# The last sequence's output projection in the bank of k, ahead of another result's turn, and products with rests placed last

## The diff under test

The output projection of sequence-layer 31 writes `p_key` in place of `p_v` and moves from the start of step 33 to the end of step 32 on TensorE, ahead of the turn of result 30; its addition to x moves on VectorE to a place ahead of the addition of result 30. In all 32 sequence-layers the output projection makes its eight products without rests of o first and waits for the rests only before the last four; the product with `w2` is ordered likewise, six and three. A load of ScalarE's Exp table in the last step is left out, and so is one wait for result 30.

```diff
+    def out_bank(b):
+        return p_key if isinstance(b, int) and b == STEPS - 1 else p_v
...
             gelu(s - 2, layer, 2)
-            act.preload_act_table_set(EXP_TABLES)
+            if there(s - 1):
+                act.preload_act_table_set(EXP_TABLES)
...
             after_step(dve, h2_turned, b - 1)
-            nc.vector.tensor_tensor(h2[0:WIN, 0:SEQ], p_v[0:WIN, :], xT[0:WIN, columns(b, layer)], ALU.add)
-            nc.vector.tensor_tensor(h2[WIN:P, 1:SEQ + 1], p_v[WIN:P, :], xT[WIN:P, columns(b, layer, 1)], ALU.add).then_inc(h2_ready, 1)
+            if out_bank(b) is p_key:
+                after_step(dve, ffn_done, b - 1)
+            nc.vector.tensor_tensor(h2[0:WIN, 0:SEQ], out_bank(b)[0:WIN, :], xT[0:WIN, columns(b, layer)], ALU.add)
+            nc.vector.tensor_tensor(h2[WIN:P, 1:SEQ + 1], out_bank(b)[WIN:P, :], xT[WIN:P, columns(b, layer, 1)], ALU.add).then_inc(h2_ready, 1)
...
         def step(s, layer):                      # VectorE
-            add_to_x(s - 2, layer)
+            if out_bank(s - 2) is p_v:
+                add_to_x(s - 2, layer)
...
             weighed_mean(s, 0, 0)
+            if out_bank(s - 1) is p_key:
+                add_to_x(s - 1, layer)
             add_result(s - 2, layer)
...
-        def project_out(b, layer, pairs):
+        def project_out(b, layer):
...
-            if 0 in pairs:
-                after_tile(pe, o_lo_ready, b, TILES - 1)
-            for c in pairs:
-                nc.tensor.matmul(p_v[:, :], w["wo_lo"][:, layer, c, :], oT_hi[:, c, :], start=(c == 0), stop=False)
-                nc.tensor.matmul(p_v[:, :], w["wo_hi"][:, layer, c, :], oT_lo[:, c, :], start=False, stop=False)
-                last = nc.tensor.matmul(p_v[:, :], w["wo_hi"][:, layer, c, :], oT_hi[:, c, :], start=False, stop=(c == PAIRS - 1))
-            if PAIRS - 1 in pairs:
-                last.then_inc(wo_done, 1)
+            dst = out_bank(b)
+            if dst is p_key:
+                after_tile(pe, rot_done[1], b, TILES - 1)
+            after_tile(pe, o_hi_ready, b, TILES - 1)
+            for c in range(PAIRS):
+                nc.tensor.matmul(dst[:, :], w["wo_lo"][:, layer, c, :], oT_hi[:, c, :], start=(c == 0), stop=False)
+                nc.tensor.matmul(dst[:, :], w["wo_hi"][:, layer, c, :], oT_hi[:, c, :], start=False, stop=False)
+            after_tile(pe, o_lo_ready, b, TILES - 1)
+            for c in range(PAIRS):
+                last = nc.tensor.matmul(dst[:, :], w["wo_hi"][:, layer, c, :], oT_lo[:, c, :], start=False, stop=(c == PAIRS - 1))
+            last.then_inc(wo_done, 1)
...
         def weigh_hidden(b, layer):
...
             for j in range(HB):
                 r = slice(0, HROWS[j])
+                after_step(pe, gated_hi_ready[j], b)
+                nc.tensor.matmul(p_v[:, :], w["w2_lo"][r, layer, j, :], gated_hi[j][r], start=(j == 0), stop=False)
+                nc.tensor.matmul(p_v[:, :], w["w2_hi"][r, layer, j, :], gated_hi[j][r], start=False, stop=False)
+            for j in range(HB):
+                r = slice(0, HROWS[j])
                 after_step(pe, gated_lo_ready[j], b)
-                nc.tensor.matmul(p_v[:, :], w["w2_hi"][r, layer, j, :], gated_lo[j][r], start=(j == 0), stop=False)
-                nc.tensor.matmul(p_v[:, :], w["w2_lo"][r, layer, j, :], gated_hi[j][r], start=False, stop=False)
-                last = nc.tensor.matmul(p_v[:, :], w["w2_hi"][r, layer, j, :], gated_hi[j][r], start=False, stop=(j == HB - 1))
+                last = nc.tensor.matmul(p_v[:, :], w["w2_hi"][r, layer, j, :], gated_lo[j][r], start=False, stop=(j == HB - 1))
...
         def step(s, layer):                      # TensorE
             scores(s - 1, 1)
             after_tile(pe, kT_ready, s - 1, 1)
             weigh(s - 1, 0, 1)
-            if layer_of(s - 3, layer) == 1:
+            if layer_of(s - 3, layer) == 1 and there(s - 1):
                 after_second(pe, result_ready, s - 3)
...
-            project_out(s - 2, layer, (0,))
-            project_out(s - 2, layer, (1, 2, 3))
+            if out_bank(s - 2) is p_v:
+                project_out(s - 2, layer)
...
+            if out_bank(s - 1) is p_key:
+                project_out(s - 1, layer)
             turn_x2(s - 2, layer)
```

## The program it belongs to

```python
def _layer(x, wqkv, qs, ksc, wo, lg, lb, w1, b1, w2, b2):
    h = shift_token(x)
    q, k, v = jnp.split(h @ wqkv, 3, axis=-1)          # to 8 heads of 64
    q, k = l2norm(q) * qs, l2norm(k) * ksc
    q, k = rotary_xpos(q, k)
    o = local_attention(q, k, v)                       # windows of 64
    x = x + o.reshape(b, n, INNER) @ wo
    h = shift_token(x)
    h = layernorm(h) * lg + lb
    a, g = jnp.split(h @ w1 + b1, 2, axis=-1)
    h = a * jax.nn.gelu(g, approximate=False)
    return x + h @ w2 + b2

for l in range(2):
    y = _layer(y, ...)
return x + state_space(xn) + y                         # y starts as xn
```

## Baseline

| | |
|---|---|
| time, median of 3 runs | 1402.01 us |
| the profiled execution: time, span | 1404.44 us, 1402.3 us |
| TensorE matmul busy, share of the span | 1300.8 us, 93% |
| VectorE, ScalarE, GpSimd busy | 1258.8, 925.8, 1076.1 us |
| 1300 to 1340 us: TensorE busy, granted clock | 39.52 of 40 us, 1.00 |
| 1363 to 1369 us | 3.47 of 6 us, 1.00 |
| 1369 to 1373 us | 4.00 of 4 us, 0.57 |
| 1373 to 1384 us | 2.07 of 11 us, 0.65 |
| 1384 to 1390 us | 5.37 of 6 us, 0.51 |
| 1390 to 1403 us | 4.84 of 13 us, 0.89 |

### Profiler output for the unedited kernel

How to read it: one execution, slowest core, us unless ns; L and a number is a source line. 1 busy time by engine, 2 the same in 40 slices (tenths; PEclk the granted TensorE clock), 3 DMA queues, 4 the chain that set the end, 5 groups by cost and what they waited for, 6 DMA issues and landing times.

```text
span 1402.3 us, 41596 instructions
## 1 busy us (share of the span) xinstructions
PE 1300.8 (93%) x14384; PEld 1065.4 (76%) x14384; DVE 1258.8 (90%) x2438; ACT 925.8 (66%) x1853; POOL 1076.1 (77%) x1236
## 2 busy tenths in 40 slices
PE   2695899999999999999999999999999999999974
PEld 2684688888888878888888888788888888878863
DVE  4535899999999999999999999999999999999972
ACT  2633577667677677777667766776766766767752
POOL 5533788888888888888888888888888888888861
PEclk9857999999999999999999999999999999999997
DMA  7432110101110111101011101111111111111100
GB/s 225 133 91 64 28 29 20 26 19 26 26 22 19 26 26 26 26 20 25 19 28 28 24 21 42 41 41 41 34 40 34 41 30 28 39 41 41 41 17 23
DMA packets 159937, 55.18 MB, mean 39 GB/s; under 512 B 122207, under 2 KB 157065, under 8 KB 159882
## 3 DMA queue, kind: packets, MB, share of 16 engines
q1 hardware_dynamic: 158970, 54.29, 16.1%
q10 hardware_dynamic: 912, 0.17, 0.1%
HBM read 12.49 MB, written 8.39 MB: 15 GB/s over the span
## 4 chain that ended last, share of the span: by engine, by line
PE 73%; DVE 10%; issue 6%; ACT 2%; POOL 1%; DVEq 1%; POOLq 0%; ACTq 0%
PE p_s L1299 7%; PE p_s L1289 6%; PE p_o L1310 4%; PE p_t L1316 4%; PE p_t L1251 4%; PE p_k L1310 4%; DVE rot L1038 3%; PE p_k L1260 3%; PE p_s L1281 2%; PE p_key L1229 2%; PE p_q L1316 2%; PE p_q L1229 2%; PE p_v L1230 2%; PE p_v L1229 2%; PE p_v L1231 2%
## 5 line engine op out<-in xcount | busy, mean ns | idle before, releaser
L787 POOL TENSOR_TENSOR qk_n<-rot 128x1024 f32<-128x1024 f32 x128 | 306.3, 2393 | 9.1 <-DVE rot L1038 8.6
L796 POOL TENSOR_TENSOR qk_n<-qk_n,rn 128x1024 f32<-128x1024 f32 x128 | 244.0, 1907 | 10.0
L804 POOL TENSOR_TENSOR oT_lo<-oT,oT_hi 128x512 fp32r<-128x512 f32 x128 | 164.8, 1289 | 10.6 <-ACT oT_hi L914 10.4
L1069 DVE TENSOR_REDUCE mx<-p_s 128x4 f32<-128x512 f32 x256 | 171.7, 681 | 0.5
L1076 DVE TENSOR_TENSOR below<-p_s,mx 128x512 f32<-128x512 f32 x256 | 169.1, 681 | 1.1
L899 ACT ACTIVATE probs<-p_s 128x512 f32<-128x512 f32 x256 | 145.9, 596 | 30.3 <-PE p_s L1299 23.7
L1038 DVE TENSOR_TENSOR rot<-p_q,turns 128x1024 f32<-128x1024 f32 x128 | 154.7, 1208 | 5.3 <-ACT sq L875 4.5
L1038 DVE TENSOR_TENSOR rot<-p_key,turns 128x1024 f32<-128x1024 f32 x128 | 155.4, 1214 | 1.4 <-POOL qk_n L787 1.3
L1048 DVE TENSOR_REDUCE ss<-sq 128x16 f32<-128x1024 f32 x128 | 155.0, 1211 | 1.0
L1299 PE MATMUL p_s<-ident,below 128*128 128x128 f32 x1024 | 149.2, 273 | 4.9 <-DVE below L1076 4.0
L907 ACT COPY oT<-p_t 128x512 f32<-128x512 f32 x128 | 74.4, 581 | 103.2 <-PE p_t L1316 103.2
(11 more groups left out here) (188 smaller groups left out, 3846.2 us busy)
## 6 DMA issues: line engine op xcount, KB each, us to landing
v_mix<-v_own SPq DMA_DIRECT2D x224, 128.0 KB, 2.7
u<-in_u SPq DMA_DIRECT2D x16, 256.0 KB, 5.3
xT<-xnT SPq DMA_DIRECT2D x32, 128.0 KB, 2.5
first_sums<-u SPq DMA_DIRECT2D x16, 256.0 KB, 2.6
acc<-first_sums SPq DMA_DIRECT2D x16, 256.0 KB, 3.2
out<-acc SPq DMA_DIRECT2D x16, 256.0 KB, 2.7
wqkv_raw<-in_wqkv SPq DMA_DIRECT2D x2, 768.0 KB, 8.9
w_raw<-in_w SPq DMA_DIRECT2D x2, 341.0 KB
```

The costliest lines, as they stand in the source:

```text
L787: nc.gpsimd.tensor_tensor(qk_n[:, r % 2].rearrange("p a (h d) -> p a h d", h=2), rot[:, 0].rearrange("p a (h d) -> p a h d", h=2), rot_swa ...
L796: nc.gpsimd.tensor_tensor(qk_n[:, r % 2], qk_n[:, r % 2], rn[:, r % 2].unsqueeze(2).to_broadcast([P, 2 * HEADS, DH]), ALU.mult).then_inc(q ...
L804: nc.gpsimd.tensor_tensor(oT_lo[:, :, at], oT[:, r % 2], oT_hi[:, :, at].bitcast(F32), ALU.subtract).then_inc(o_lo_ready, 1)
L1069: nc.vector.tensor_reduce(mx[:, g, :], p_s[g][:, :, :], AX.X, ALU.max).then_inc(max_done[g], 1)
```

## Forecast, written ahead of the run

TensorE was taken to bound the steady steps, one dependent chain the end. Gains of 4.8 + 0.45 + 0.5 = 5.75 us took 1402.0 us to 1396.3 us, range 1392.5 to 1400.0 us.

## On the chip

About level: a run takes 0.42% less time than it did.

The changed kernel takes 1396.67 us, the median of 20 runs (1393.73 to 1402.18 us); runs of the kernel before beside them had a median of 1402.93 us (1398.07 to 1411.64 us). The ratio is 0.9958, with a 95% interval of 0.9945 to 0.9971: faster by 0.3 to 0.55%, about 5.9 us. The twenty times of the changed kernel lie in two groups, 13 from 1393.7 to 1398.5 us and 7 from 1400.6 to 1402.2 us; the two means differ by 5.6 us, so the gain does not hang on where the median falls. The profiled execution took 1396.71 us, with a span of 1394.6 us.

A forecast was written before the change was run, and what follows sets the result against it.

The forecast's parts named there:

- the gain would lie at the end alone: Last sequence's dependent chain: the change acts there; the new product order in other steps moves nothing TensorE waits for.
- 4.8 us for the projection right behind the hidden products: Output projection of 31: twelve products run through after the hidden products, the last starting near 1368.1 us, before 1372.90 us.
- the wait that the projection leaves behind: Before the change, the projection stands behind the turn of result 30 and that result's addition, which ends at 1368.62 us.
- the rests that come in time for the last four products: Projection of 31: rests ready at 1367.19 us, when about seven of the eight products without rests have begun.
- 0.45 us for the table load left out: Very end: the load holds the last rounding until 1393.53 us, its product is ready at 1393.07 us; 0.45 us back.
- 0.5 us for one product behind the last rest in place of three: End of the last feed-forward part: fewer products follow the last rest, gaining about 0.5 us.
- the clock could go either way in the feed-forward stage: Last feed-forward stage: it will meet other clock levels than before, in either direction; no size given.
- The strongest way to the other side: All 32 steps: four added waits each break the product stream, costing 10.2 us, giving 1406.5 us; held unlikely, slower 0.04.

## Afterwards

### Why the prediction was right, and what of its reasons was not

The main cause of the measured 5.9 us is the chain behind the last attention tile, which has nothing to overlap with, and in it the last sequence's output projection. The addition of that projection to x starts 5.68 us after the last turn of o (the transposition of the last attention tile's output on TensorE) and not 10.49 us, that is 4.81 us; two shorter waits at the very end bring 0.88 us. The predicted time was 1396.3 us, the measured one is 1396.67 us.

- **That the gain would lie at the end alone, and the repeated steps stay as they are.** Right. 29 steps take 1119.97 us before and 1120.02 us after.
- **4.8 us for the projection right behind the hidden products.** The size was right, 4.81 us, and so were the wait that the projection leaves behind and the rests that come in time for the last four products (the prediction has about seven products begun by then; by its own figures, and in the trace, it is all eight). What fell short is the account of where the 4.8 us come from. They were booked as one term, the distance that the projection moves, and more than half of them needs no move: in the kernel before, with only TensorE's first wait for the other sequence's result dropped, the addition came 2.59 us earlier, and so it did with everything changed except the place and the bank. That wait held TensorE idle for 0.83 us, and from the first of the twelve products to the addition it then took 4.60 us; without the wait it took 3.08 us. The remaining 0.24 us is that the first product can begin beneath the end of the turn before it. The prediction saw that these products ran at less than full clock and had no term for it; 1.52 us of its 4.8 us are that clock.
- **What the place itself is worth.** With the projection moved and the wait dropped but the products in the old order, TensorE stood idle for 1.78 us until GpSimd had the last rests of o, and the addition started 7.57 us after the last turn of o, only 0.33 us before the kernel without the move (7.90 us). The order of products, those without rests first, brought the other 1.89 us. So the 4.81 us are 2.59 us for the wait with the clock, 0.33 us for the place in the old order, and 1.89 us for the order at the new place. The order needs the place: where the projection was not moved, the rests were there before its first product, 4.34 against 4.82 us after the last turn of o. The split holds for parts added in this order: at the new place the projection also stands ahead of the wait, so moving it would get past the wait too. No run moves it and keeps the wait.
- **0.45 us for the table load left out.** Right. The four traces with the load have 1.22 to 1.23 us from the last gated product to its rounding, the four without it 0.78 to 0.79 us; that is 0.44 us. No run changed the load alone. The load itself takes 1.28 us in the traces, and the rest of it lay beneath VectorE's product. The Trainium skill, page "ScalarE: Activation LUTs", section "What ACT_TABLE_LOAD costs", has about 1283 ns for the load, which the traces show, and about 1380 ns of drain on top for every switch. Here the load starts 0.02 us after the activation before it ends (1391.54 + 0.69 = 1392.23, then 1392.25 us), and the next instruction 0.01 us after the load ends (1392.25 + 1.28 = 1393.53, then 1393.54 us), so here the load cost no more than itself, and the measurement decides.
- **0.5 us for one product behind the last rest in place of three.** Right, slightly high: with this order put back alone the last addition came 0.44 us later.
- **That the clock could go either way in the feed-forward stage.** In the profiled executions it added 0.74 us to the gain. But the kernel before, executed again, had that 0.74 us shorter stage too, so it is not the change's.
- **The strongest way to the other side: four more waits per step, 0.08 us each, 10.2 us in all.** Refuted by the 29 steps above. It is not that the new order hides such a cost: with the old orders and their fewer waits put back, 29 steps take 1120.01 us. In this kernel four more waits per step, already met and between products of 512 columns, cost TensorE nothing that 1120 us show.

On the clock: in both executions of the kernel with the wait, the granted clock fell from 2.4 to 1.2 GHz within the first products of the projection (1.00 and then 0.50 in the profile). TensorE had done 0.63 us of work in the 3.16 us before the first of them. Without the wait the granted clock stayed at 1.00 in all six traces, in four of which the projection was also moved; in the two where it was not, the same 0.63 us of work led straight into the projection, after 1.70 us of idle time. The Trainium skill, page "TensorE: Matmul & The Clock Gate", section "Part 1: The HAM clock gate", has it that throttled is the default state and activity releases it; the traces agree: the first products of the last feed-forward part, which follow idle time, were issued at a granted clock of 0.50 in all eight, and those of its third gate at 1.00. Idle time just ahead of the work does not alone decide it, though. The last three products of all follow the same 0.66 to 0.67 us of idle time, in the same code, in both executions of the kernel before and in the kernel with only the wait dropped, and only in the last did the granted clock fall. How many of the unprofiled runs had the fall in the projection was not measured. With only the wait dropped the kernel was not measurably faster (ratio 0.9992, interval 0.9975 to 1.001): that this wait is worth 2.59 us at the addition is shown by traces, and how much of it reaches the end in a mean run stays open.

### What to carry to other kernels

Price each wait in the stretch where a pipeline empties and no other work covers it: in the traces here one line that waited for a result nobody needed yet held back the addition behind it by 2.59 us, more than the move to another bank and its new order together brought after it was dropped (2.22 us). Where a sum has terms that depend on a late operand, issue the others first; this pays only where the sum starts before that operand is ready. When a stretch ran at half clock, split the expected gain into idle time, clock and work before naming its cause.

### What the runs showed of the hardware that was not expected

A difference of 0.83 us in idle time went with a difference of 1.76 us in the time that followed it, from the end of the turn of result 30 to the addition of the projection, idle time left out (4.60 us in the kernel before, 2.84 us with the wait dropped). Of the 1.76 us, 0.24 us is the first product's start after a break; the other 1.52 us is the clock, nearly twice the idle time that went before it.

The same stage, from the first to the third gate of the last feed-forward part, took 6.64 us in one execution of the kernel before and 5.90 us in the other: the twelve products of the first two gates were 0.43 us apart to the end in the one, and mostly 0.23 us apart from the eighth on in the other. The first pass varied by more: TensorE's first product of the layers started between 116.2 and 124.0 us in eight traces whose code up to there is the same. No run shows why.
